# A decoder of four layers on one core: first part with four units in flight on two PSUM banks each and no constant product, rotary angles in four strips

**Profiler page.** The page is one execution under the profiler, slowest core; times in us unless marked ns, Lnnn a source line. Parts: engine busy times, 40 slices in busy tenths (PEclk is TensorE's granted clock), DMA queues, the critical chain, the costliest instruction groups (busy, mean ns, idle before and its releaser), DMA issues.

```text
span 1524.1 us, 43988 instructions
## 1 busy us (share of the span) xinstructions
PE 1403.8 (92%) x19476; PEld 1227.7 (81%) x19476; DVE 1054.4 (69%) x2951; ACT 624.9 (41%) x1253; POOL 128.7 (8%) x267
## 2 busy tenths in 40 slices
PE   4999999999998689999988999988999988999986
PEld 3888888888884358989777998977998977998876
DVE  5758668578576958656677766678776677865666
ACT  4334344353364844532432543433543332542322
POOL 2111111111111000010000000000000000000000
PEclk9999999999999779999998999999999999999998
DMA  8000000000001110000000000000000000000001
GB/s 295 2 2 2 2 2 2 2 3 2 2 3 35 34 71 2 1 2 4 2 2 2 1 2 3 2 2 2 2 2 3 3 2 2 1 2 3 3 1 29
DMA packets 6525, 20.38 MB, mean 13 GB/s; under 512 B 2240, under 2 KB 4288, under 8 KB 5696
## 3 DMA queue, kind: packets, MB, share of 16 engines
q1 hardware_dynamic: 6336, 17.58, 3.2%
HBM read 16.53 MB, written 1.05 MB: 12 GB/s over the span
## 4 chain that ended last, share of the span: by engine, by line
PE 44%; DVE 13%; ACT 3%; issue 1%; POOL 1%; DVEq 0%
PE PS L2056 6%; PE PS L1917 6%; PE PS L1629 4%; PE PS L1663 4%; PE PS L1642 3%; PE PS L1674 3%; PE PS L1927 3%; DVE X L2434 2%; PE PS L1654 2%; PE PS L641 1%; PE PS L2366 1%; PE PS L493 1%; DVE AR L2427 1%; DVE mx L591 1%; PE PS L502 1%
## 5 line engine op out<-in xcount | busy, mean ns | idle before, releaser
L493 PE MATMUL PS<-CC 128*128 128x128 f32 x1460 | 204.5, 283 | 0.0
L493 PEld LDWEIGHTS PS<-CC 128*128 128x128 f32 x1460 | 185.8, 197 | 4.5 <-issue 0.5
L482 POOL TENSOR_SCALAR SC<-mv 128x2 f32<-128x2 f32 x96 | 19.7, 205 | 1223.2 <-DVE mv L470 1222.9
L2056 PE MATMUL PS<-AR,PA 64*64 64x256 f32 (+45 forms) x2624 | 112.4, 298 | 1.0 <-ACT AR L2144 0.9
L1917 PEld LDWEIGHTS PS<-AR 64*64 64x64 f32 x3072 | 103.9, 134 | 7.1 <-issue 2.5
L1917 PE MATMUL PS<-AR 64*64 64x32 f32 (+1 forms) x3072 | 107.9, 219 | 1.4 <-issue 1.0
L474 DVE TENSOR_SCALAR xn<-X,mv,SC 128x128 f32<-128x128 f32 x192 | 57.7, 343 | 56.3 <-POOL SC L485 55.7
L641 PEld LDWEIGHTS PS<-vo,AR 128*64 128x64 f32 x2560 | 81.9, 138 | 16.4 <-issue 6.6
L2056 PEld LDWEIGHTS PS<-AR,PA 64*64 64x64 f32 x2624 | 88.0, 132 | 7.2 <-issue 2.5
L641 PE MATMUL PS<-vo,AR 128*64 128x18 f32 x2560 | 88.5, 212 | 4.4 <-DVE AR L1584 2.2
L591 DVE TENSOR_REDUCE mx<-PS 128x8 f32<-128x512 f32 x96 | 60.4, 681 | 18.7 <-PE PS L745 18.7
(11 more groups left out here) (419 smaller groups left out, 3071.8 us busy)
## 6 DMA issues: line engine op xcount, KB each, us to landing
WC<-in_cw SPq DMA_DIRECT2D x1, 5438.5 KB, 19.1
PA<-in_fd SPq DMA_DIRECT2D x1, 2624.0 KB, 9.7
PA<-in_stat SPq DMA_DIRECT2D x2, 1280.0 KB, 6.1
CC<-in_const SPq DMA_DIRECT2D x1, 1065.0 KB, 8.2
out<-X SPq DMA_DIRECT2D x1, 1024.0 KB, 5.1
PA<-in_aw SPq DMA_DIRECT2D x1, 975.0 KB, 11.4
AR<-in_raw SPq DMA_DIRECT2D x1, 832.0 KB, 8.2
AR<-in_intw SPq DMA_DIRECT2D x1, 576.0 KB, 9.1
```

What stands on the lines that cost most here:

```text
L493: T.matmul(bank[int(b)][:, 0:P], lhsT=ident, rhs=CC[:, 0:P], start=True, stop=True)
L2056: m = T.matmul(out_[:, :, first:SEQ], lhsT=FD[rows, tap:tap + 64], rhs=d.vp[rows, :, first + 1 - shift:SEQ + 1 - shift], start=starts, sto ...
```

**Starting point.**

- time, median of 3 runs: 1527.18 us (1524.0 to 1532.17)
- profiled execution, its own time: 1525.39 us
- its span: 1524.1 us
- mean granted TensorE clock: 0.974
- busy: PE, PEld, DVE, ACT, POOL: 1403.8, 1227.7, 1054.4, 624.9, 128.7 us
- constant products (line 493), both stages: 1460 matmuls, 204.5 us busy

**Computes.**

```python
def _layernorm(x, axis=-1, eps=1e-05):
    m = jnp.mean(x, axis=axis, keepdims=True)
    v = jnp.var(x, axis=axis, keepdims=True)
    return (x - m) / jnp.sqrt(v + eps)
...
x = x + _L0_attn_ref(_layernorm(x), ...)     # linear attention over the head's 8 x 8, then softmax
x = x + _L0_xattn_ref(_layernorm(x), ctx_1024, ctx_1024, ...)   # 16 heads of 8, softmax over 64 keys
x = x + _L0_ffn_ref(_layernorm(x), ...)      # 128 -> 384 gated, -> 128
x = x + _L1_attn_ref(_layernorm(x), ...)     # 16 heads of 8, softmax
x = x + _L1_xattn_ref(_layernorm(x), ctx_1024, ctx_1024, ..., L1_xattn_P)   # scores mixed over heads by P
x = x + _L1_ffn_ref(_layernorm(x), ...)      # quantised with maxima over the whole tensor
x = x + _L2_attn_ref(...)
x = x + _L2_xattn_ref(...)
x = x + _L2_ffn_ref(...)
x = x + _L3_attn_ref(...)
x = x + _L3_xattn_ref(..., fside_BxSx3_0, fside_BxSx3_0, ...)   # rotary, angles from the coordinates
x = x + _L3_ffn_ref(...)
return x
```

**Modification.**

- First stage: four streams instead of two (the quartet: the two old ones and two called third and fourth), so two rounds of four units instead of four rounds of two. Each has two PSUM banks (banks 0 to 3 of one tensor shared by two streams) and an arena of 5632 columns. The fourth stream's arena and the small tiles of the two new streams lie in WC, the tile of the later stages' weights, so its load of 5.4 MB is issued after the first stage and no longer in the prologue.
- To fit two banks, the attention with plain heads does its four strips in two pairs, one pair after the other in the same two banks; the one with mixed heads keeps its scores in bank 0 and its transposed exponentials in bank 1, one group of heads after the other, each waiting for the bank's last reader; L0_ffn does its three chunks of 128 hidden features one after the other (three tanh, six DVE operations instead of two). The arithmetic on the elements is the same.
- FILL_A is empty: no constant products in the first stage. The turn tables of the first stage are new. Those of the third stage are as they were.
- Second stage: the transposed angles are written by sixteen products into four strips of 32 partitions of one bank (before: four steps in two banks), copied by four copies, and the eight products with the selectors read their strip; the sines of the last two chunks are made after the first output chunk. Three idle products of two (tensor_idle(1, 2)) are put in, each after a product chunk is made.

```diff
-        S.dma_start(WC[:, :], cw_d).then_inc(wc_there, 16)
...
+            unit = i * (len(quartet) if part == "a" else NS) + st.s
+            tile, col = unit * TS, unit * ST
...
+        for s, st in enumerate(later, NS):
+            st.s = s
+            st.xn, st.xb, st.on = (spare(TS, P).rearrange("p (j d) -> p j d", j=TS) for _ in range(3))
...
+        quartet = [*streams, *later]
...
+        def tensor_heads(st, k, w, src):
+            ps, AT = st.ps, st.ar[:, 2048:4096]
+            qm, km = operands(st)
+            yield from tensor_queries(st, k, w, src)
+            T.wait_ge(*st.act.at(f"{k}.values1"))
+            T.wait_ge(*st.dve.at(f"{k}.operands"))
+            strips = [(r, slice(32 * r, 32 * r + 32)) for r in range(GR)]
+            for pair in (strips[0:2], strips[2:4]):
+                if pair[0][0]:
                     yield
+                    T.wait_ge(*st.dve.at(f"{k}.most1"))
                 for q in range(SQ):
+                    for r, rows in pair:
+                        m = T.matmul(ps[:, r % 2, q * P:(q + 1) * P], lhsT=qm[rows, q, :, :], rhs=km[rows, q, :, :],
                                      start=True, stop=True)
                         if q == SQ - 1:
                             m.then_inc(*st.pe.up(f"{k}.scores{r}"))
...
+        def tensor_mixed(st, k, w, src):
+            ps, (E, AT, qp, _, kf) = st.ps, mixing(st)
+
+            def scores(r):
+                if r == 0:
+                    T.wait_ge(*st.act.at(f"{k}.values1"))
+                else:
+                    T.wait_ge(*st.dve.at(f"{k}.below{r - 1}"))
...
+                            m = T.matmul(ps[64 * h:64 * h + 64, 0, o:o + SEQ], lhsT=qp[:, r // 2, q, (2 * g + h) % 8, :],
+                                         rhs=kf[:, q * SEQ:(q + 1) * SEQ], start=True, stop=True)
...
+            def turned(r):
+                T.wait_ge(*st.act.at(f"{k}.exps{r}"))
+                if r:
+                    T.wait_ge(*st.act.at(f"{k}.turned{r - 1}"))
+                for n in range(4):
+                    m = T.transpose(ps[:, 1, n * P:(n + 1) * P], E[:, (4 * (r % 2) + n) * P:(4 * (r % 2) + n + 1) * P], ident)
...
+            for n in range(3):
+                t1, h = ar[:, n * ST:(n + 1) * ST], ar[:, (3 + n) * ST:(4 + n) * ST]
+                V.wait_ge(*st.act.at(f"{k}.tanh{n}"))
+                V.scalar_tensor_tensor(h, t1, 1.0, ps[:, n % 2, 0:ST], ALU.add, ALU.mult).then_inc(*v.up())
+                yield
+                V.wait_ge(*v.now())
+                V.tensor_tensor(h, h, ps[:, n % 2, ST:2 * ST], ALU.mult).then_inc(*v.up(f"{k}.gated{n}"))
+                yield
...
+        for st in quartet:
+            st.ps = PS[st.s // 2][:, 2 * (st.s % 2):2 * (st.s % 2) + 2, :]
+            st.ar = WC[:, 0:ARENA_A] if st.s == 3 else flat[:, st.s * ARENA_A:(st.s + 1) * ARENA_A]
+        FILL_A = ("")
...
-            take_turns([part(st) for st in streams] + fill, TURNS_A[engine])
+            take_turns([part(st) for st in quartet] + fill, TURNS_A[engine])
...
+        def tensor_angles():
+            for n in range(4):
+                for j in range(4):
+                    m = T.matmul(bank[0][strip(n), j * P:(j + 1) * P], lhsT=sc8[:, 4 * n + j, :], rhs=ident, start=True,
+                                 stop=True)
+            m.then_inc(*main.pe.up("angles"))
...
-            T.wait_ge(*a.at("rotation11"))
-            tensor_rotation(2)
-            tensor_rotation(3)
-            tensor_idle(2, 4)
+            T.wait_ge(*a.at("angles"))
+            for n in range(4):
+                tensor_rotation(0, n)
+            tensor_rotation(1, 0)
+            tensor_rotation(1, 1)
+            for c in range(NC - 1):
+                T.wait_ge(*v.at(f"product.made{c}"))
+                tensor_idle(1, 2)
             tensor_scales("product", AM[:, 12:13])
...
+        S.dma_start(WC[:, :], cw_d).then_inc(wc_there, 16)
         S.dma_start(stat, stat_d[:, 0:NSTAT // 2]).then_inc(stat_there, 16)
         tensor_l1_ffn()
```

More of the change, by code:

```diff
@@ L210, in decoder @@
         stream_sems = [[sem(f"{e}_stream{s}") for e in engine_names] for s in range(NS)]
+        later = [Stream([sem(f"{e}_{label}") for e in engine_names], label, known) for label in ("third", "fourth")]
         streams = [Stream(stream_sems[s], s, known) for s in range(NS)]
@@ L528, in scalar_values @@
                 A.copy(st.vo[rows, :, g, :, 0:HD],
-                       st.ps[rows, bank, 0:SQ * SEQ].rearrange("p (n h d) -> p n h d", h=2, d=HD)).then_inc(
+                       st.ps[rows, bank, o:o + SQ * SEQ].rearrange("p (n h d) -> p n h d", h=2, d=HD)).then_inc(
                     *st.act.up(f"{k}.values{g}"))
[L532 to L585, removed]
@@ L707, in keys @@
                 tensor_values(st, k, src, w(f"{k}_Wv"), 1)
+            yield from tensor_norm(st, k, early=(keys,))
+            T.wait_ge(*st.act.at(f"{k}.xt"))
+            for n, wn in enumerate(("Wq", "Wqp")):
+                m = T.matmul(ps[:, 0, n * ST:(n + 1) * ST], lhsT=w(f"{k}_{wn}"), rhs=st.xt[:, :], start=True, stop=True)
+            m.then_inc(*st.pe.up(f"{k}.qk"))
+            yield
+            qm = ar[:, 0:2 * ST].rearrange("p (q h t) -> p q h t", q=SQ, h=2)
+            km = ar[:, 2 * ST:4 * ST].rearrange("p (q h t) -> p q h t", q=SQ, h=2)
@@ new lines, in tensor_rope_attention @@
+            T.wait_ge(*st.act.at(f"{k}.operands"))
+            T.wait_ge(*st.dve.at(f"{k}.operands"))
+            for q in range(SQ):
+                for r in range(GR):
+                    rows = slice(32 * r, 32 * r + 32)
+                    m = T.matmul(ps[:, r, q * P:(q + 1) * P], lhsT=qm[rows, q, :, :], rhs=km[rows, q, :, :],
+                                 start=True, stop=True)
+                    if q == SQ - 1:
+                        m.then_inc(*st.pe.up(f"{k}.scores{r}"))
+            yield
@@ new lines, in tensor_rope_attention, with scalar_rope_attention, keys @@
+            yield from tensor_turned(st, k, qm, km)
+            yield from tensor_features(st, k)
+            yield
+            T.wait_ge(*st.act.at(f"{k}.biased"))
+            yield from tensor_project(st, k, w(f"{k}_Wo"))
+            yield
+        def scalar_rope_attention(st, k, w):
+            ps, ar, a = st.ps, st.ar, st.act
+            qm, km = (ar[:, o:o + 2 * ST].rearrange("p (q h t) -> p q h t", q=SQ, h=2) for o in (0, 2 * ST))
+            def keys():
+                A.wait_ge(*st.pe.at(f"{k}.keys"))
+                yield
+                scalar_values(st, k, 1)
+            yield from scalar_norm(st, k, early=(keys,))
+            rq = ar[:, 4 * ST:8 * ST].rearrange("p (c n t) -> p c n t", c=2, n=2)
+            A.wait_ge(*st.dve.at(f"{k}.rotated"))
+            for n, (dst, mask) in enumerate(((qm, "parity"), (km, "pair"))):
+                A.activation(dst[:, :, 1, :], rq[:, 0, n, :].rearrange("p (q t) -> p q t", q=SQ), ACT.Copy,
+                             scale=cc(mask)[:, 1:2]).then_inc(*a.up(f"{k}.operands" if n else None))
+            yield
+            yield from scalar_turned(st, k, float(1 / np.sqrt(np.float32(HD))))
+            A.wait_ge(*st.pe.at(f"{k}.features"))
+            A.activation(st.ot[:, :], ps[:, 1, 0:ST], ACT.Identity, bias=w(f"{k}_bv")).then_inc(*a.up(f"{k}.biased"))
+            yield
+            yield
@@ new lines, in vector_rope_attention @@
+        def vector_rope_attention(st, k, w, rope):
+            ps, ar, v = st.ps, st.ar, st.dve
+            qm, km = (ar[:, o:o + 2 * ST].rearrange("p (q h t) -> p q h t", q=SQ, h=2) for o in (0, 2 * ST))
+            yield from vector_norm(st, k)
+            V.wait_ge(*st.pe.at(f"{k}.qk"))
+            rq = ar[:, 4 * ST:8 * ST].rearrange("p (c n t) -> p c n t", c=2, n=2)
+            for c, biases in enumerate((("bq", "bk"), ("bqp", "bkp"))):
+                for n, bias in enumerate(biases):
+                    V.scalar_tensor_tensor(rq[:, c, n, :], ps[:, 2 * n, c * ST:(c + 1) * ST], w(f"{k}_{bias}"),
+                                           rope[:, c, :], ALU.add, ALU.mult).then_inc(*v.up())
+            yield
+            V.wait_ge(*v.now())
+            V.tensor_tensor(rq[:, 0, :, :], rq[:, 0, :, :], rq[:, 1, :, :], ALU.add).then_inc(*v.up(f"{k}.rotated"))
+            yield
+            V.wait_ge(*v.now())
+            for n, (dst, mask) in enumerate(((qm, "parity"), (km, "pair"))):
+                V.tensor_scalar(dst[:, :, 0, :], rq[:, 0, n, :].rearrange("p (q t) -> p q t", q=SQ),
+                                cc(mask)[:, 0:1], None, ALU.mult).then_inc(*v.up(f"{k}.operands" if n else None))
+            yield
+            yield from vector_maxima(st, k)
+            yield from vector_weigh(st, k, None)
+            yield
+            yield
+            V.wait_ge(*st.pool.at(f"{k}.xb"))
+            yield from vector_project(st, k, 1.0, st.xb[:, :, :])
+            yield
@@ L713, in tensor_attention @@
                 yield from keys()
[L714 to L717, removed]
```

(178 more changed lines are left out.)

305 lines of the change are left out of this document (129 added, 176 removed), and 77 rows, old and new, of the table TURNS_A.

**Forecast.** The prediction took DVE to bound the first stage once four chains run, with PE close behind. 1527 us, less 79 (first stage), plus 1 (load), less 3 (second stage) gave 1446; it said 1444 us, range 1412 to 1486.

**Outcome.** New time over old: 0.970, so faster.

The changed kernel takes 1484.94 us (median, 1476.05 to 1494.05) against 1529.03 us for the kernel before: a ratio of 0.970, with a 95% interval of 0.966 to 0.974 (the two medians alone would give 0.971). The forecast was 1444 us, with 1412 to 1486 as its range. The profiled execution took 1494.05 us (span 1492.3), the longest of its four and the one with the lowest mean clock (0.941, against 0.947 to 0.959).

What follows compares the result with a forecast made beforehand.

Steps and rivals of the forecast that it cites:

- DVE as the bound of the whole first stage, with PE behind it: First stage: with four chains DVE's 300 us at 87% busy give 345 us, 79 less than 424; PE at 281 us.
- PE's own work: First stage: PE's work without constant products, 66 us of 100, about 281 us in all.
- waits for readers: First stage: the two banks make each chain wait for its own readers; no separate size given.
- a milder dip: First stage: a fall of PE's granted clock smaller than to about 0.5, held to be in the range; no size given.
- A rival of the forecast: First stage: a static order of four chains blocking at its queue's head leaves 380 us, kernel 1482; no separate chance given.
- strongest way to the other side: First stage: without constant products PE's clock falls to about 0.5, kernel near 1640 us; held unlikely, slower overall 0.05.
- The second stage: Second stage: strips take steps off PE and ACT, but DVE is nearly full, so they give 2 or 3 us.
- The load of 5.4 MB: At the barrier: takes 19 us, first used on PE some 25 us into the second stage; given 1 us.
- The third stage was to stay: Third stage: no change of time was forecast.
- its own sum of 1446 us: Whole kernel: 1527 - 79 + 1 - 3 = 1446 us; the forecast then said 1444.

**Why the prediction was right in its direction, and near the end of its range in its size.**

**What made the kernel faster: four chains overlap where two did not.** The forecast said that with two units (of 256 tokens each) in flight each engine idles for the others. The run that took the constant products away from the kernel before, and left two units in flight, shows how much: its first stage took 482.3 us, with PE idle for 123 us and a clock of 0.83. With four units in flight, also without constant products, the stage takes 383.9 us, with PE idle for 32 us (383 - 351) and a clock of 0.93. That is 98 us less for nearly the same work on DVE (297 and 291 us), although the strip products now go in pairs. The new turn tables came with the four units; what they give by themselves was not measured. Against the kernel before (434.6 us), which covered its gaps with constant products, 51 us are left, and with them the kernel is 3.0% faster.

**The step that failed: DVE as the bound of the whole first stage, with PE behind it.** The forecast took 300 us of DVE at 87% busy as the length, 345 us, and put PE behind it with 281 us of own work. It counted the stage from 38 us on; by that count the stage took 374 us, and it gave 50.7 us where 79 were forecast. From here on the stage is counted from the first norm at 29 us, 383.9 us. DVE was busy for 291 us of it, 76%. From 75 to 200 us and from 275 to 400 us PE was busy for 249.4 of 250 us and DVE for 179 (72%): PE was the bound there. In the other 133 us, mostly the starts of the two rounds of four units, DVE was busy for 112 us (84%), near the share of the forecast, and nearly all of PE's idle time lies there. The term that was mis-sized is PE's own work. In the kernel before it was 289 us (416 busy, less 127 of constant products); after, it is 351 us busy at a clock of 0.93. Taking the lost clock off (0.07 of 383 us is 27 us) leaves an estimate of 324 us of work at full speed, or somewhat more, as part of the lost clock fell where PE was idle. The stage is then about 324 us of work, 27 us of lost clock and 32 us of idle time.

Two things made PE's time grow:

- *The two banks split the strips.* Four strips of 32 rows that went through PE side by side in four banks now go in two pairs, and a step of one pair takes as long (0.22 us) as a step of all four did. This order put alone into the kernel before made its first stage 24 us longer (434.6 to 458.6 us) and the kernel 1.6% slower. The forecast named the banks only as waits for readers. What the pairs cost in the changed kernel itself is not shown: with half of the strip products left out its stage was 1 us shorter, as the clock fell.
- *The clock.* It was 0.99 in this stage and is 0.93. The forecast had a milder dip in its range, but not in its sum. At the start of each of the two rounds all four units are in the same sublayer, where DVE is the fuller engine. From 225 to 250 us PE was busy for 16.6 us of 25 and DVE for 20.9, at a clock of 0.67.

**A rival of the forecast came near the measured time, and by another way.** It said that a static order of four chains that blocks at its queue's head would leave the stage at 380 us and the kernel at 1482 us; 374 us and 1485 us were measured. But in the 250 us in which PE is full it stood idle for 0.6 us in all, so its queue was not blocked there. What it waited elsewhere, mostly for DVE, is at most the 31 us of idle time that is left. The match of the numbers is chance, and there is luck in the time lying 1 us inside the stated range, which ends at 1486 us.

**Leaving work out showed how the clock answers.** With half of the strip products left out of the changed kernel, its first stage was 1 us shorter, with maxima over 64 columns in place of 512 it was 4 us shorter, and with both 24 us. In the run with half of the strips PE was still busy for 48.4 of the 50 us from 75 to 125 us, but at a clock of 0.52 and 0.66 in the two halves of it, against 1.00 and 0.86 with all strips. Over the stage the clock fell from 0.93 to 0.86, an estimated 27 us of PE's speed. The Trainium skill, page "TensorE: Matmul & The Clock Gate", section "What's actually happening", says that PE's clock is gated by how busy PE has lately been. The traces agree in kind: this run had less for PE to do and a lower clock, and so had the kernel before without constant products, at 0.83. Why both omissions together gave 24 us stays open: the clock, at 0.90, had come back in part, and each engine may have hidden the other's gain.

**The constant products.** They were taken to cover idle time and to cost nothing, and their removal to be harmless for the clock because PE would be over 80% busy with its own work. The second half was nearly right (a clock of 0.93, not 0.5). With two units in flight it would have been wrong: taken out alone they made the kernel 3.3% slower. That is, in kind, what the forecast held as its strongest way to the other side, and less in size: a clock of 0.83 and not 0.5, and 359 us of PE's work and not over 500.

**The second stage** was to give 2 us and took 1 (99.5 to 100.7 us). No gain of the angles' strips shows; the load, the strips and the idle products were not measured apart. The load of 5.4 MB, moved behind the barrier, landed 15.6 us after its issue, and no wait of PE for it shows, as said. The two loads issued behind it landed after a median of 12.1 us, against 6.1 us before, but PE's one wait for them was the same 5.91 us in both kernels.

**The third stage was to stay, and took 18 us more in the profiled execution** (961 to 979 us), with the same records on PE (12782) and busy times of DVE and ACT within 0.2%. Its clock was 0.96 against 0.98. In the traces of the six other kernels, whose code there is the same, it took 965 us at a clock of 0.98 (two of them) and 968 to 970 us at 0.97 (four); kernels with two and with four units in the first stage are in both groups. So the length goes with the clock, and no effect of the change is seen. The profiled execution was the slowest of four, so the median holds less of this. The error of the forecast, 41 us (1485 and 1444), adds up by an estimate from the traces: 28 us of the first stage (50.7 us gained for 79), 3 us of the second, 5 us left for the third in the medians, 2 us of a higher time before (1529.03 for 1527.18), and 2 us by which the forecast went below its own sum of 1446 us.

**What to carry to other kernels.**

When an engine is padded with constant work, its own work and its clock have to be looked at apart: ask what fills the gaps once the padding goes, and count that, before the padding is called free or wasteful. More units in flight on fewer PSUM banks can cost matmul time and not only waits: here two banks meant that products of 32 rows went in pairs, and a step of a pair took as long as a step of four. Look at the stage in short windows before one engine is called its bound: the average of 76% for DVE hid 250 us in which PE was full. Where two engines were each busy for over three quarters of the stage, relief for one of them alone gave 1 to 4 us, and for both 24.

**What the runs showed of the hardware that was not expected.**

Work taken from PE came back as a lower clock: with 768 fewer records in the stage (4624 for 5392) PE's busy time fell by 12 us of 351 and its clock from 0.93 to 0.86. From 75 to 100 us it was 0.52 for 1.00, with PE busy for 24.2 of 25 us. Anyone who leaves work out of PE to see what it costs has to read the clock beside the time. Constant products taken away did the same on a larger scale, 0.99 to 0.83, and made the stage 48 us longer. One more thing: over eight traces the same third stage took between 961 and 979 us, in the order of its granted clock (0.98 to 0.96).
